# Attention and quantized FFN over a layer-normed input on 8 cores: four column-slab buffers, own buffers for the first query group, row statistics at the end of a tile, first weights by plain loads

## The chip, the cores and the metric

The kernel runs as one program on the 8 cores of one Trainium2 chip; every core has its own rows and never talks to another one. The time is device microseconds of the slowest core, from the launch's own measurement. A profile of one execution gives, for each core, the span from its first to its last instruction and the clock that TensorE was granted. All rows below are of core 4, the slowest of the profiled execution.

## The reference, cut to what matters

```python
x  = embedded                                   # [4, 4096, 2048] float32
xn = layernorm(x)                               # per row, eps 1e-5
# attention, causal, one head
K, Q, V = xn @ Wk.T, xn @ Wq.T, xn @ Wv.T       # each weight [2048, 2048]
scores  = where(causal, Q @ K.T / sqrt(2048), -inf)
att     = round((softmax(scores) @ V) * 10000) / 10000
# FFN, int8 fake quantization: value -> round(value / s) * s, s = max|.| / 127
xq = fake_quant(xn, per row)
kq = fake_quant(kernel, per column)             # kernel [2048, 2048]
y  = relu(xq @ kq + fake_quant(bias))
ffn = fake_quant(y, per row)
return x + att + ffn
```

## The kernel before, in words

**Who does what.** Two cores share one of the four batches. Of its 32 blocks of 128 rows, a core owns every second one (`xo`, 16 blocks, 2048 rows: the queries) and also reads the others (`xe`), because keys and values need all 4096 rows. All five engines run hand-written programs; the order on every engine is the order of the code, and semaphores are the only link. DMAs are issued by SP (plain, float32 to float32 or bf16 to bf16), by ACT (stores) and by POOL (those that also convert a type: float32 to bf16, int8 to bf16).

**The stages on TensorE.** A unit is 16 accumulating matmuls of 128x512.
1. M = Wq^T Wk, eight passes of eight units (line 303 for the first pass, line 321 for the rest). The first pass needs `WQ[0]` and the first half of `WK` (`w0_loaded0` to `3`, one semaphore for each quarter of the contraction); each later pass needs its `WQ[a]`.
2. Q' = xc M for the own rows, xc being the rows less their mean, transposed: 64 units, line 341, four row groups n of 16 units. Between the units the FFN kernel is quantized, one slab z of 128 columns for every four units (a quarter): SP loads the slab into `FR` (`fk_load`, line 1057), DVE takes column maxima (`fk_max`, L717), TensorE transposes them (L270), DVE works out the scale, TensorE spreads it (L274), DVE multiplies (L737), ACT rounds to int8 (`nk_round`, L541), POOL stores the slab (`nk_out`). `FR` has two buffers, so `fk_load(z)` waits for `nk_round(z-2)`. In the last four quarters ACT also starts on the other core's rows: `row_sums` and `row_norm`, lines 494 to 509.
3. The FFN: 16 row tiles of four units, line 365, tiles 0 and 1 interleaved. A tile needs `NXB` (two halves, int8 rows read back as bf16), all of `NK`, and free PSUM banks: DVE evicts each unit (L800), then works off the tile (`y_tile`: bias, row maximum, scale), ACT applies relu and rounds (L578). `row_scales(20 + i)` for the other rows stands in `y_tile(i)` ahead of the bias. After unit (i, k=1) of tiles 0, 4, 8, 12 TensorE spreads the means of four of the other blocks (`spread_other_mu`, L293); ACT copies them (`MUO`, L594), POOL subtracts them (`XCo`, L1021) and stores the result as keys (`xcT_d`).
4. Scores by query group g = 0 to 3 (L413), P x xn (L432). Key blocks `KR` and xn blocks `XR` share one ring of three buffers, whose uses are listed by `ring_uses()`; SP issues them in that order (`use_load`), the query blocks `QB` between them (`q_load`).
5. The product with Wv, 64 units (L461), the sum with x and the FFN's part, and the stores.

**What sets the order around the change.** SP works off one list: items (row blocks into the ring `RG` of four), in the Q' stage alternating with `fk_load(z)`, later `use_load`. A wait in it holds all behind it. POOL's list in the Q' stage is, for each z: `xt_store(z+4)`, `nk_out(z)`, and `nxb_load` and `nk_load` at fixed z. `SLABS` gives the order of the column slabs; slabs 8 to 11 come first.

## Time and profile before

| what | value |
|---|---|
| median of 3 runs (lowest to highest) | 1551.65 us (1550.71 to 1552.73) |
| the profiled execution, its own time | 1547.36 us |
| its span on the slowest core (core 4) | 1545.8 us |
| spans of the 8 cores | 1529.5 to 1545.8 us |
| matmul, elementwise and other work: busy share of PE, DVE, ACT, POOL | 91%, 41%, 35%, 10% |
| mean granted TensorE clock, core 4 | 0.968 of full speed |
| chain that ended last: PE, DMA, ACT, DVE | 73%, 13%, 6%, 3% |

The span is what the instructions of core 4 take from first to last; the profiled execution's own time is 1.6 us more, and the median of the runs another 4.3 us. TensorE is busy for nine tenths of the span, so the time lies in its matmuls, in the gaps between them, and in stretches in which it is granted a lower clock.

### The profile page before, as it was taken

The page shows a single profiled execution, that of the slowest core. Times are in us where ns is not written, and L with a number is a line of the kernel's source. Part 1 is how long each engine was busy: PE and PEld are TensorE (multiplying, and loading weights), DVE is VectorE, ACT ScalarE, POOL GpSimd, SP SyncE. Part 2 cuts the span into 40 slices and gives each one's busy share as a digit, 9 for nine tenths or more (in the row PEclk, how much of TensorE's full clock was granted, in tenths as well). Part 3 has the DMA queues.
Part 4 walks back from the last instruction along what each step waited for, and adds up shares of the span by engine and source line. Part 5 has one row for each costly group of instructions (what it writes and reads, how often), then busy time and mean ns, then how long its engine had stood idle before and what let it go on. Part 6 is the DMA issues. An engine that isn't in the chain of part 4 may idle for free.

```text
span 1545.8 us, 18507 instructions; the slowest of 8 cores (1529.5 to 1545.8 us)
## 1 busy us (share of the span) xinstructions
PE 1413.3 (91%) x6830; PEld 672.6 (44%) x6945; DVE 630.0 (41%) x820; ACT 538.9 (35%) x602; POOL 147.8 (10%) x135
## 2 busy tenths in 40 slices
PE   5899999988897749799997979999999999999998
PEld 2344444443443324344443534554455544444443
DVE  0045865656562224666564514414332111043333
ACT  0245764444455542665411130230023110143333
POOL 3000001010110103264340000000000000000000
PEclk9999999999999879899998999999999999999999
DMA  9997787786755773697958495675566998459642
GB/s 145 172 220 189 230 237 218 223 254 231 218 176 185 231 262 109 238 323 257 302 187 279 137 280 184 203 256 187 184 208 219 317 328 303 183 159 309 223 172 91
DMA packets 94360, 341.20 MB, mean 221 GB/s; under 512 B 7712, under 2 KB 48960, under 8 KB 69440
## 3 DMA queue, kind: packets, MB, share of 16 engines
q1 hardware_dynamic: 33120, 245.58, 49.1%
q0 software_dynamic: 14000, 56.66, 14.4%
q10 hardware_dynamic: 47152, 37.77, 7.5%
q8 instruction: 57, 0.93, 0.2%
q14 instruction: 31, 0.25, 0.1%
HBM read 268.70 MB, written 77.61 MB: 224 GB/s over the span
## 4 chain that ended last, share of the span: by engine, by line
PE 73%; DMA 13%; ACT 6%; DVE 3%; issue 3%; POOL 0%; ACTq 0%; another core or an unknown queue 0%; DVEq 0%; SPq 0%; POOLq 0%
PE pspool L432 14%; PE pspool L413 14%; PE pspool L461 14%; PE pspool L365 12%; PE pspool L321 11%; PE pspool L341 5%; DMA FR<-fker 5%; DMA WQ<-wq 3%; ACT NKS L541 3%; DMA KR<-xcT_d 2%; DMA xn_d<-XN 1%; DMA NXB0b<-nxT_d 1%; DVE U L819 1%; ACT XN L498 1%; ACT XN L494 1%
## 5 line engine op out<-in xcount | busy, mean ns | idle before, releaser
L341 PE MATMUL pspool<-XC,M 128*128 128x512 bf16 x1002 | 238.0, 395 | 1.5 <-issue 0.4
L461 PE MATMUL pspool<-WV,PXB 128*128 128x512 bf16 x1003 | 220.1, 379 | 2.0 <-ACT PXS L640 0.9
L321 PE MATMUL pspool<-WK,WQ 128*128 128x512 bf16 x878 | 194.6, 381 | 6.7 <-DMA WQ<-wq 4.4
L413 PE MATMUL pspool<-KR,QBe 128*128 128x512 bf16 (+1 forms) x909 | 191.0, 370 | 6.8 <-DMA KR<-xcT_d 5.8
L341 PEld LDWEIGHTS pspool<-XC,M 128*128 128x128 bf16 x1024 | 103.2, 101 | 124.2 <-issue 19.2
L461 PEld LDWEIGHTS pspool<-WV,PXB 128*128 128x128 bf16 x1024 | 100.1, 98 | 121.9 <-issue 1.3
L432 PE MATMUL pspool<-PTb,XR 128*128 128x512 bf16 (+3 forms) x752 | 146.2, 352 | 0.7
L413 PEld LDWEIGHTS pspool<-KR,QBe 128*128 128x128 bf16 x928 | 91.1, 98 | 106.3 <-issue 8.1
L321 PEld LDWEIGHTS pspool<-WK,WQ 128*128 128x128 bf16 x896 | 88.0, 98 | 112.9 <-issue 8.9
L620 ACT ACTIVATE PB<-SRall,TMP,SQ 128x1024 bf16<-128x1024 f32 (+3 forms) x40 | 44.3, 1109 | 204.9 <-DVE TMP L854 192.3
L640 ACT ACTIVATE PXS<-pspool 128x512 bf16<-128x512 f32 x64 | 38.1, 595 | 212.2 <-PE pspool L432 180.6
L432 PEld LDWEIGHTS pspool<-PTb,XR 128*128 128x128 bf16 x768 | 72.0, 98 | 70.7
L651 ACT ACTIVATE V<-pspool,cst,LS 128x512 f32<-128x512 f32 x64 | 49.6, 779 | 138.7 <-PE pspool L461 122.4
L432 PE MATMUL pspool<-PTa,XR 128*128 128x512 bf16 (+3 forms) x500 | 92.5, 338 | 5.1 <-ACT PXS L640 4.7
L507 ACT ACTIVATE XN<-RG,ST 128x2048 bf16<-128x2048 f32 x32 | 66.8, 2088 | 84.7 <-DVE ST L711 76.1
L867 DVE TENSOR_TENSOR SRall<-pspool,RB 128x512 f32<-128x512 f32 x56 | 38.7, 691 | 139.8 <-PE pspool L413 137.8
L924 DVE SCALAR_TENSOR_TENSOR RES<-V,RES 128x2048 f32<-128x2048 f32 x15 | 34.4, 2292 | 145.1 <-ACT V L659 144.6
L1021 POOL TENSOR_TENSOR XCo<-RG,MUO 128x2048 bf16<-128x2048 f32 x16 | 73.6, 4602 | 125.2 <-ACT MUO L594 106.1
L365 PE MATMUL pspool<-NK,NXB0a 128*128 128x512 bf16 x256 | 62.1, 387 | 22.4 <-DMA NXB0b<-nxT_d 22.4
L800 DVE TENSOR_TENSOR U<-pspool,SKB 128x512 f32<-128x512 f32 x64 | 42.7, 689 | 93.9 <-PE pspool L365 93.6
L682 DVE TENSOR_REDUCE TMP<-RG 128x1 f32<-128x2048 f32 x16 | 36.4, 2278 | 88.9 <-DMA RG<-xo 88.9
L717 DVE TENSOR_REDUCE MSK<-FR 128x128 f32<-128x2048 f32 x16 | 36.6, 2285 | 75.8 <-DMA FR<-fker 75.8
(120 smaller groups left out, 1427.1 us busy)
## 6 DMA issues: line engine op xcount, KB each, us to landing
KR<-xcT_d SPq DMA_DIRECT2D x20, 2048.0 KB, 10.8
RG<-xo SPq DMA_DIRECT2D x16, 1024.0 KB, 8.4
xn_d<-XN ACTq DMA_DIRECT2D x32, 512.0 KB, 9.9
RG<-xoT SPq DMA_DIRECT2D x16, 1024.0 KB, 9.5
FR<-fker SPq DMA_DIRECT2D x16, 1024.0 KB, 6.3
RG<-xe SPq DMA_DIRECT2D x16, 1024.0 KB, 8.5
RG<-xeT SPq DMA_DIRECT2D x16, 1024.0 KB, 10.0
WS<-wv SPq DMA_DIRECT2D x16, 1024.0 KB, 16.6
```

Of the source, the lines that this page charges most:

```text
L321: i = p.matmul(bank(b), WQ[a][:, c, 128 * t:128 * t + 128], WK[:, h, c, 512 * n:512 * n + 512], start=(c == 0), stop=(c == 15))
L341: i = p.matmul(bank(b), Mt[k // 8][:, k % 8, c, :], XC[n % 2][:, c, :], start=(c == 0), stop=(c == 15))
L365: j = p.matmul(bank((x + 6) % 7), NXB[n % 2][c // 8][:, c % 8, 128 * t:128 * t + 128], NK[:, 4 * k:4 * k + 4, c, :], start=(c == 0), stop= ...
L413: i = p.matmul(o, QB[g][:, c, 128 * t:128 * t + 128], mv, start=(c == 0), stop=(c == 15))
L432: i = p.matmul(bank(b)[:, 128 * t:512], XR[n % 3][:, k, 128 * (u % 2):128 * (u % 2) + 128], PT[g % 2][:, k, 128 * t:512], start=(m == 0), ...
L461: j = p.matmul(bank(x % 8), PXB[g % 2][:, c, 128 * t:128 * t + 128], WV[:, k, c, :], start=(c == 0), stop=(c == 15))
L507: a.activation(XN[k], RG[it % 4], AF.Identity, scale=ST[:, tt, 0:1], bias=ST[:, tt, 3:4]).then_inc(s_xn, 1)
L541: a.activation(NKS[z % 2], x.rearrange("p (f c) -> p c f", c=16), AF.Copy).then_inc(s_nk, 1)
L620: a.activation(PB[x % 4][:, 0:w], SRall[:, o:o + w], AF.Exp, bias=TMP[:, 28 + t:29 + t], scale=SQ[:, i:i + 1], accum_out=LP[:, i, j:j + 1] ...
L651: a.activation(V[i % 4][:, 512 * k:512 * k + 512], bank(x % 8), AF.Identity, scale=LS[:, i:i + 1], bias=CMAG).then_inc(s_v, 1)
L800: v.tensor_tensor(U[i % 2][:, 512 * f:512 * f + 512], bank((x + 6) % 7), SKB[:, 512 * f:512 * f + 512], op=ALU.mult).then_inc(s_u, 1)
L1021: g.tensor_tensor(XCo[m % 2], RG[it % 4].rearrange("p (c e) -> p c e", c=4), MUO[n % 2].rearrange("p (o e) -> p o e", o=1).to_broadcast([1 ...
```

## The change

1. **First weights.** The first quarter of the first pass's weights (3 of 12 loads, 3 MB in float32) is no longer converted by POOL's DMA but loaded plain by SP into the `RG` buffers, and converted by ACT (one piece) and DVE (two pieces). `wq` for the later passes is laid out by column halves, with a semaphore for each half, so that a pass starts with the first half.
2. **Four slab buffers.** `FR` gets two more buffers, in the place of `WQ[2]` (free after unit 40 of M). `FB` says which slab goes where: slabs 13 and 15 both use the buffer of slab 11, because `FR[0]` is given up early to `NXB0b`. `fk_load(z)` waits for the slab that last used its buffer, and the first two loads go out ahead, inside the items. Slabs are taken in their natural order; 0 to 11 are stored and read back, 12 to 15 go straight to `NK`.
3. **`NXB0b` and `NXB1`.** The second half of `NXB0` is loaded after `nk_out(10)` instead of after `nk_load(7)`; both halves of `NXB1` are loaded at POOL's item m = 1, behind the first `XCo`, instead of ahead of it.
4. **FFN row statistics.** `row_scales(20 + i)` moves to the end of `y_tile(i)`; `spread_other_mu` of tiles 4, 8 and 12 stands after the unit with k = 3 instead of k = 1; that of tile 0 stays where it was.
5. **First query group.** Its eight xn blocks get buffers of their own (`XR0`, 0.5 MB each, where `NK` was), leave the ring, and are loaded among the key blocks of group 1. `QBo` is loaded after the third use (the first key block of group 1) and waits only for the last relu; the waits for the FFN's stores move to DVE (first eviction into `PTb`) and to the last stage's loads.

```diff
-    for g, kind in ((0, 'S'), (1, 'S'), (0, 'X'), (2, 'S'), (1, 'X'), (3, 'S'), (2, 'X'), (3, 'X')):
+    for g, kind in ((0, 'S'), (1, 'S'), (2, 'S'), (1, 'X'), (3, 'S'), (2, 'X'), (3, 'X')):
...
-SLABS = [8, 9, 10, 11, 0, 1, 2, 3, 4, 5, 6, 7, 12, 13, 14, 15]
+FB = [2, 3, 0, 1] * 3 + [2, 1, 3, 1]
...
-        FR = [at(f"FR{i}", 96 + 8 * i, [E]) for i in range(2)]
+        FR = [at(f"FR{i}", o, [E]) for i, o in enumerate((96, 104, 32, 40))]
...
+        XR0 = [at(f"XR0{h}", 36 + 4 * h if h < 7 else 0, [8, 256], BF16) for h in range(8)]
...
                 for c in range(16):
-                    if c % 4 == 0:
+                    if c == 0:
+                        p.wait_ge(s_c0a, 1)
+                        p.wait_ge(s_c0d, 1)
+                    elif c == 2:
+                        p.wait_ge(s_c0d, 2)
+                    elif c % 4 == 0:
                         p.wait_ge(s_w0[c // 4], 48)
...
-                    if h == 0:
-                        p.wait_ge(s_wq[a], 32)
                     for t in range(4):
+                        if h == 0 and t % 2 == 0:
+                            p.wait_ge(s_wq[2 * a + t // 2], 16)
...
-                        for z in range(4 * k, min(4 * k + 4, 8)):
+                        for z in range(4 * k, min(4 * k + 4, 12)):
                             p.wait_ge(s_nkl[z], 16)
...
-                    if k == 1 and i % 4 == 0:
+                    if i % 4 == 0 and k == (1 if i == 0 else 3):
                         spread_other_mu(n)
...
+                a.wait_ge(s_h0[0], 16)
+                a.activation(WK[:, 0, 0:2, :].rearrange("p c e -> p (c e)"), RG[0], AF.Copy).then_inc(s_c0a, 1)
                 a.wait_ge(s_cst, 3)
...
+                v.wait_ge(s_h0[1], 16)
+                v.tensor_copy(WQ0[:, 0:4, :].rearrange("p c e -> p (c e)"), RG[1]).then_inc(s_c0d, 1)
+                v.wait_ge(s_h0[2], 16)
+                v.tensor_copy(WK[:, 0, 2:4, :].rearrange("p c e -> p (c e)"), RG[2]).then_inc(s_c0d, 1)
...
-                    if i < 12:
-                        row_scales(20 + i)
...
                     v.reciprocal(TMP[:, 24 + k:25 + k], TMP[:, 21:22]).then_inc(s_ry, 1)
+                    if i < 12:
+                        row_scales(20 + i)
...
+                    if g == 1 and q == 0:
+                        for j in range(2):
+                            v.wait_ge(s_nyst[j], 128)
+                            v.wait_ge(s_xos[j], 256)
...
                     nk_out(z)
+                    if z == 10:
+                        nxb_load(0, 1)
                     if z == 12:
-                        for y in range(3):
+                        for y in (0, 1, 2, 8):
                             nk_load(y)
...
-                for h in range(2):
-                    nxb_load(1, h)
...
-                    if m in (5, 9):
+                    if m in (1, 5, 9):
...
                 def fk_load(z):
-                    if z < 2:
-                        sp.wait_ge(s_m, 64)
-                    else:
-                        sp.wait_ge(s_nk, z - 1)
+                    b = FB[z]
+                    if b in FB[:z]:
+                        sp.wait_ge(s_nk, z - FB[:z][::-1].index(b))
+                    else:
+                        sp.wait_ge(s_m, 40 if b >= 2 else 64)
...
                     elif h == 1:
-                        for j in range(2):
-                            sp.wait_ge(s_nyst[j], 128)
-                            sp.wait_ge(s_xos[j], 256)
+                        sp.wait_ge(s_ny, 16)
...
-                    if n == 1:
+                    if n == 2:
                         q_load(1)
+                    if n in (3, 4):
+                        for h in range(4 * n - 12, 4 * n - 8):
+                            xr0_load(h)
```

`FB[:z][::-1].index(b)` counts back to the slab that last used the buffer, so `fk_load(13)` waits for `nk_round(11)` and `fk_load(15)` for `nk_round(13)`; every other one waits for a slab four or more back.

**POOL, end of the Q' stage**, from `nk_out(10)` (the store `nk_d<-NKS`) on; `NK<-nk_d` are the slabs read back. Before:

```order
L975 DMA nk_d<-NKS_57 128x2048
L951 DMA nxT_d<-NXS_56 128x2048
L955 DMA xcT_d<-XC_54 2048x1x256 x2
L975 DMA nk_d<-NKS_58 128x2048
L982 DMA NK<-NKS_57 128x2048
L988 DMA NK<-nk_d 128x2048 x3
L982 DMA NK<-NKS_58 128x2048
L988 DMA NK<-nk_d 128x2048 x4
L982 DMA NK<-NKS_57 128x2048
L988 DMA NK<-nk_d 128x2048
L969 DMA NXB0b<-nxT_d 128x4096
```

Now:

```order
L1000 DMA nk_d<-NKS_57 128x2048
L995 DMA NXB0b<-nxT_d 128x4096
L977 DMA nxT_d<-NXS_56 128x2048
L981 DMA xcT_d<-XC_54 2048x1x256 x2
L1000 DMA nk_d<-NKS_58 128x2048
L1005 DMA NK<-NKS_57 128x2048
L1013 DMA NK<-nk_d 128x2048 x4
L1005 DMA NK<-NKS_58 128x2048
L1013 DMA NK<-nk_d 128x2048 x4
L1005 DMA NK<-NKS_57 128x2048
L1013 DMA NK<-nk_d 128x2048 x4
L1005 DMA NK<-NKS_58 128x2048
```

`NXB0b` has gone from behind the last read-back slab to ahead of the last row store `nxT_d<-NXS`, and the last group of read-backs is four slabs instead of one.

**POOL, start of the FFN**, from `nk_out(15)` on. Before:

```order
L982 DMA NK<-NKS_58 128x2048
L969 DMA NXB1a<-nxT_d 128x4096
L969 DMA NXB1b<-nxT_d 128x4096
L1021 TENSOR_TENSOR XCo_75<-RG_78,MUO_72 128x2048
L1026 DMA xcT_d<-XCo_75 128x4x256 x2
L1021 TENSOR_TENSOR XCo_76<-RG_80,MUO_72 128x2048
```

Now:

```order
L1005 DMA NK<-NKS_58 128x2048
L1046 TENSOR_TENSOR XCo_77<-RG_80,MUO_74 128x2048
L1051 DMA xcT_d<-XCo_77 128x4x256 x2
L995 DMA NXB1a<-nxT_d 128x4096
L995 DMA NXB1b<-nxT_d 128x4096
L1046 TENSOR_TENSOR XCo_78<-RG_82,MUO_74 128x2048
```

The two `NXB1` loads have gone from ahead of the first `XCo` to behind it and its two stores.

**SP, scores of groups 0 and 1**, from the load of the second key block on (`KR` key blocks, `RB` their scale rows, `QBo` and `QBe` the query blocks of groups 1 and 2, `XR0` in the second list's numbers XR00 to XR03 the xn blocks of group 0). Before:

```order
L1090 DMA KR1_84<-xcT_d 128x8192
L1108 DMA RB1_102<-r_d 128x512
L1074 DMA QBo_96<-q_d 128x8192
L1090 DMA KR2_85<-xcT_d 128x8192
L1108 DMA RB0_101<-r_d 128x512
L1090 DMA KR0_83<-xcT_d 128x8192
L1108 DMA RB1_102<-r_d 128x512
L1074 DMA QBe_95<-q_d 128x8192
L1090 DMA KR1_84<-xcT_d 128x8192
L1108 DMA RB0_101<-r_d 128x512
L1090 DMA KR2_85<-xcT_d 128x8192
L1108 DMA RB1_102<-r_d 128x512
```

Now:

```order
L1114 DMA KR2_87<-xcT_d 128x8192
L1138 DMA RB0_111<-r_d 128x512
L1098 DMA QBo_106<-q_d 128x8192
L1114 DMA KR0_85<-xcT_d 128x8192
L1138 DMA RB1_112<-r_d 128x512
L1128 DMA XR00_91<-xn_d 128x2048
L1128 DMA XR01_92<-xn_d 128x2048
L1128 DMA XR02_93<-xn_d 128x2048
L1128 DMA XR03_94<-xn_d 128x2048
L1098 DMA QBe_105<-q_d 128x8192
L1114 DMA KR1_86<-xcT_d 128x8192
L1138 DMA RB0_111<-r_d 128x512
```

The key block ahead of `QBo` is new there; four of the eight xn blocks now stand between the key blocks of group 1, where before all eight came after the last of them.

## Rows read from the trace of the kernel before

**Rows 1.** Waits of TensorE, core 4, whole span: total us, times, longest.

```profile
PE pspool L270 <- DVE MSK L717: 39.0, 12, 6.9
...
PE pspool L413 <- DMA KR<-xcT_d: 15.6, 2, 9.8
```

**Rows 2.** Windows, core 4: start:end, length, busy by engine, PEclk, DMA share, GB/s.

```profile
16.40:57.80 41.40, 31.40 (x127) 13.06 (x130) 0.00 (x0) 5.31 (x9) 0.00 (x0) 0.96 1.03 166
...
256.00:544.30 288.30, 247.76 (x1100) 115.62 (x1120) 146.45 (x127) 134.33 (x118) 27.50 (x42) 0.93 0.68 219
...
1139.00:1320.00 181.00, 179.11 (x998) 91.63 (x1015) 33.27 (x42) 34.14 (x56) 0.00 (x0) 1.00 0.88 293
```

**Rows 3.** Timeline, PE and ACT, start: start us, us, engine, line, [idle before <-releaser].

```profile
51.99 1.28 ACT L518 ACT_TABLE_LOAD   x1 [51.99 <-PE pspool L303]
...
53.29 4.03 ACT L518 ACTIVATE M<-pspool 128x512 bf16<-128x512 f32 x8
...
57.78 74.37 PE L321 MATMUL pspool<-WK,WQ 128*128 128x512 bf16 x329 [4.36 <-DMA WQ<-wq]
```

**Rows 4.** DMA landing of the four row-block loads issued at 70.09 to 71.4 us.

```profile
DMA to landing us min/median/max: 14.6/24.1/32.8
```

**Rows 5.** Timeline of TensorE, Q' stage.

```profile
265.18 0.30 PE L270 MATMUL pspool<-identf,MSK 128*128 128x128 f32 x1
...
279.35 0.27 PE L270 MATMUL pspool<-identf,MSK 128*128 128x128 f32 x1
...
460.73 7.07 PE L341 MATMUL pspool<-XC,M 128*128 128x512 bf16 x31
...
491.40 0.33 PE L270 MATMUL pspool<-identf,MSK 128*128 128x128 f32 x1 [5.23 <-DVE MSK L717]
```

**Rows 6.** Chain that ended last, 455 to 580 us: start us, us, what.

```profile
462.56 10.77 DMA nxT_d<-NXS
...
473.41 2.01 ACT XN L494 x2
...
482.47 6.22 DMA FR<-fker
```

**Rows 7.** Timeline of ACT and PE, and a DMA issue (KB, us to landing), Q' to FFN.

```profile
546.78 1.10 ACT L560 ACTIVATE QO<-pspool 128x512 bf16<-128x512 f32 x2
...
NK<-nk_d POOLq DMA_DIRECT2D x8, 512.0 KB, 10.1
...
566.67 3.54 PE L365 MATMUL pspool<-NK,NXB0a 128*128 128x512 bf16 x8 [22.38 <-DMA NXB0b<-nxT_d]
```

**Rows 8.** Timeline in the FFN, one costly group, DMA issues at 655:690 and 480:560.

```profile
601.09 0.60 ACT L594 ACTIVATE MUO<-pspool 128x512 f32<-128x512 f32 x1 [0.66 <-ACT XN L507]
...
603.63 2.00 ACT L578 ACTIVATE NYS<-U,TMP 128x2048 int8<-128x2048 f32 x1 [1.95 <-DVE TMP L826]
...
L1021 POOL TENSOR_TENSOR XCo<-RG,MUO 128x2048 bf16<-128x2048 f32 x16 | 73.6, 4602 | 125.2 <-ACT MUO L594 106.1
...
624.46 1.89 PE L365 MATMUL pspool<-NK,NXB1a 128*128 128x512 bf16 x8
...
642.36 2.04 PE L293 MATMUL pspool<-identf,ST 128*128 128x128 f32 x8 [10.82 <-DVE ST L711]
...
NXB0b<-nxT_d POOLq DMA_DIRECT2D x1, 1024.0 KB, 11.4
...
NXB1b<-nxT_d POOLq DMA_DIRECT2D x1, 1024.0 KB, 21.0
```

**Rows 9.** Timeline of SP and PE, scores, and a DMA issue at 805:840 us.

```profile
820.24 0.32 SPq L1108 DMA_DIRECT2D RB<-r_d  x1
...
834.36 13.14 PE L413 MATMUL pspool<-KR,QBo 128*128 128x512 bf16 x47 [9.80 <-DMA KR<-xcT_d]
...
915.14 74.22 PE L413 MATMUL pspool<-KR,QBe 128*128 128x512 bf16 x345 [5.76 <-DMA KR<-xcT_d]
...
QBo<-q_d SPq DMA_DIRECT2D x1, 2048.0 KB, 9.4
```

118 lines of the change are left out of this document (72 added, 46 removed).

## The prediction, as it was put on record

> **What bounds the kernel now.** I read the waits of TensorE first, then the windows, the timeline of its engine around each wait, and the chain that ended last. TensorE is busy for 91% of the span, and its waits end on five things. Four slab maxima a group hold it in the Q' stage, 39.0 us in 12 waits [rows 1]; the start of the FFN waits 22.4 us for `NXB0b` [rows 7]; one spread waits 10.8 us for row statistics [rows 8]; the scores wait 15.6 us in two places for loads [rows 1, 9]; pass 1 of M waits 4.4 us for its weights [rows 3]. A wait costs more than itself, since the granted clock falls in it: 0.93 on average in the Q' stage, 1.00 where the work is unbroken [rows 2], and the first eight matmuls after the long wait take 3.54 us, 0.44 each, against 0.22 in an unbroken stretch (7.07 us for 32, of which the record shows 31) [rows 5, 7].
>
> All sums are against the profiled execution, 1547.4 us (span 1545.8). The median of the runs is 4.3 us higher, and so is the forecast.
>
> **First weights: -3 us.** While the first pass runs the DMA engines are full, share 1.03 [rows 2], and a plain load moves the same float32 bytes as a converting one. So the last quarter of the pass's weights lands when it did, and the pass ends when it did; an early first matmul is worth nothing. What goes is the 4.4 us wait at 57.78, as pass 1 now starts on half of `WQ[1]`. Next in line is the eviction: pass 1 needs five units evicted, ACT starts them at 53.29 and does eight in 4.03, so the fifth is out at 55.8, and the table load of 1.28 ahead of them [rows 3] is now done at the first conversion: 54.6. That is 3.1 earlier. Bounds: 5 if the early loads also fill the queue's slow first microseconds, a loss of 2 if they come late (rival C).
>
> **Q' stage, four slab buffers: -32 us.** From the transpose at 265.18 to the next at 279.35 a quarter without waits takes 14.17 us [rows 5]. Sixteen are 226.7; with 39.0 of waits that is 265.7 of the window's 288.3 [rows 2]. The other 22.6 are the three spreads of the group means, about 5 (an estimate from 2.04 for eight such matmuls at the lower clock, rows 8), and the clock, 17.5, or 1.5 for each of the 12 waits. Now `fk_load(z)` goes out a quarter or more ahead for all slabs but 13 and 15, so a load of 6 us [rows 6] is hidden even at twice that; DVE and ACT each have some 14 us of work or less in a quarter, so I expect ten of the 12 waits gone.
>
> Two stay. Slab 13 waits for `nk_round(11)`, and that stands behind `row_sums(16)`, which waits for the last row store. Counted from the start of quarter 12 (460.73, rows 5), the store went out at 1.8 and landed 10.8 later; `row_sums` began at 12.7; the slab load went out 9.1 after it (473.41 to 482.47) and took 6.2; the transpose followed 2.7 after the landing (491.40) [rows 5, 6]. But `NXB0b` now stands ahead of that store in POOL's queue: half a microsecond of issue and 1 MB ahead in the same rings. Nothing shows two such in a row; I take 5 for it, half of the 11.4 that such a load takes by itself [rows 8], with bounds 0.5 and 11. So the store lands at 18, the load goes out at 27, lands at 33, and the transpose comes at 36. It is due at 14.17 + 7.1 = 21.3: a wait of 14.8. Slab 15 waits for `nk_round(13)` with the old chain, 5.2 [rows 5]. With 4 for the clock: 226.7 + 5 + 14.8 + 5.2 + 4 = 255.7, against 288.3. Bounds: 38 (no cost of `NXB0b`), 20 (below, A).
>
> **Start of the FFN: -14 us.** `NXB0b` lands some 40 us before it is needed. Late next is the last eviction of Q', over at 547.9 or 3.6 after the last matmul, and then, for the third unit, slabs 6 and 7: `nk_round(14)` ended at 546.8, two or three POOL issues bring that to 4.2, landing 10.1 later at 14.3 after the last matmul [rows 7]. TensorE would be there at 4 + 9 = 13. So about 5 us of waits instead of 22.4. Four 1 MB row loads go out at the same moment, and four read-backs instead of one; I add 3: -14. Bounds: 17, and 6 if the read-backs take 21.0 like the load in rows 8.
>
> **FFN: -12 us, +2 us.** With the statistics behind the tile's own work, relu(i) no longer waits for `row_sums`, and the spread of tile 4, two units later, finds block 23 long done: 10.8 [rows 8] and 1.5 of clock go. The tile's chain costs DVE nothing extra. But `MUO` waits for `row_norm(20)`, which now follows all of tile 0: relu(0) started at 603.63, `MUO` at 601.09 with `row_norm` just ahead [rows 8], so `MUO` moves from 34.4 to about 39.8 after the start of the FFN (566.67). `XCo` takes 4.6 and its two stores 2.2 of issue; the `NXB1` loads, now behind them, go out by 47.6 and land 11.4 later, at 59.0. Tile 4 started at 57.8 (624.46). A new wait of 1 to 2 us: I take 2. Bounds 0 and 10 (21.0 instead of 11.4).
>
> **Scores: -10 us.** `QBo` now waits behind the `RB` load that went out at 820.24, and takes 9.4: it lands at 830.0, with its key block long there, against 834.36 [rows 9]: -4.3. The 5.8 before 915.14 [rows 9] goes, because group 2's key blocks no longer queue behind the xn blocks, and 1.5 of clock. Against it, 2 MB of xn blocks and 2 MB of `QBe` now stand ahead of group 1's third key block. At some 270 GB/s (an estimate: two loads of 2 MB, issued from 818, were in when TensorE went on at 834.36) it lands about when it is needed, 28 us after the start of the group: +1.5. Bounds: 15 and 4.
>
> **Sum:** -3 - 32 - 14 - 12.3 + 2 - 10 = -69.3: 1478.1 for the profiled execution, **1482** for the median.
>
> **Rivals.**
> A. *The slab loads were not all of it.* All 12 waits end on the same DVE maximum, and behind it may stand ACT: in the last four quarters it has row sums, a norm, a rounding and four evictions, close to 14 us. If these keep 3 us a quarter and the `NXB0b` queue costs its full 11, the stage gives 18 instead of 32: 1496. For it: the chain there runs through ACT more than DMA [rows 6]. Against: the first eight quarters have none of that work.
> B. *Loads late in the FFN and the scores.* The moved transfers all start when many others do: read-backs +8, `NXB1` +8, key blocks +3: 1501.
> C. *The first quarter comes late.* Four plain 1 MB loads beside POOL's queue took 14.6 to 32.8 us to land [rows 4]. At that pace the three first ones land at 16, 22 and 28, TensorE starts at 23 instead of 16.4, is held again at 29, and its other 112 matmuls at 0.22 end at 54.5, after the 53.4 of before. The gain of 3 is gone: 1485. The Trainium skill (DMA: Bandwidth & Descriptors, Issuing engines are not separate DMA queues) says that DMAs of SP, ACT and POOL run on the same 16 engines and interleave; by that rule, C. Rows 4 bear it out for later loads; at the start SP is first, with nothing queued ahead.
> D. *Better.* `NXB0b` costs the store nothing (a wait of 9 instead of 15), tile 4 and the key blocks do not wait, and the last four quarters run clean: 1470.
> E. *Slower than before: the clock.* Price 0.22 us for each matmul granted the lower of the two levels (1.2 instead of 2.4 GHz). It decides the sign once some 315 more matmuls of the Q' stage, the FFN and the scores than today get it, 69.3 / 0.22. For it: the clock falls around waits, and one wait grows from 5 to 15 us. Against it: 998 matmuls at 1.00 with hardly a wait [rows 2], which is what the stages become. If it held through half of Q', 512 matmuls, it would be 113 us: 1595.
>
> That the change does not do what it says is excluded by the order of instructions shown.
>
> **How the numbers follow.** Forecast 0.54, A 0.15, B 0.12, C 0.06, D 0.10, E 0.03. From D to A and B together with the bounds: 1467 to 1505. About 0.2% is what a measurement of this kernel can tell from no change; only E comes near or beyond it, so faster 0.97, same 0.01, slower 0.02.
>
> **What would show it.** Pass 1 starts 2 to 4 us earlier on an ACT eviction. The slab transposes of quarters 1 to 12 have no wait, those of 13 and 15 have 9 to 20 and about 5, and the Q' window has a clock of 0.97 or more. The gap before the FFN is 4 to 9 us and ends on ACT or `NK`, not on `NXB0b`. No wait at the spread of tile 4, a short one at tile 4's first unit on `NXB1`. Group 1 starts on `QBo`; no wait between group 0's product and group 2's scores. Wrong would be: waits of 3 us or more in most quarters (A), a wait above 8 us at tile 4 (B), pass 1 no earlier (C), or a mean clock below 0.968 (E).

## The result, and where the time went

The changed kernel takes **1514.06 us** (median of 4 runs, 1513.03 to 1516.35) against 1552.19 us before on the same chip (1550.71 to 1554.16): a ratio of **0.9756, 95% interval 0.9739 to 0.9772**. Forecast were 1482, range 1467 to 1505. It is faster, but by 38 us and not by 69, and outside the range. The profiled execution took 1516.35 us, span 1514.8, slowest again core 4; before, 1547.4 and 1545.8. So 31.0 us of span are to be found. In some executions of any of these kernels the cores of one die or of both are granted a lower clock and take longer: times, ratios and intervals here leave such executions out, and means over cores leave out such cores (two in `e1` and `e4`, four in `e3`, all in `e8`).

The stages of core 4 after the change, from the windows of its trace (start:end, length, busy time by engine, PEclk, DMA share, GB/s): M from its second pass, the Q' stage, the FFN, groups 0 and 1 of the scores, and the rest up to the product with Wv.

```profile
54.96:258.58 203.62, 195.94 (x894) 89.84 (x913) 111.74 (x201) 109.20 (x141) 2.19 (x4) 0.98 0.87 214
258.58:511.10 252.52, 234.97 (x1099) 113.69 (x1119) 143.28 (x126) 134.31 (x118) 28.55 (x44) 0.97 0.81 245
515.27:780.67 265.40, 234.75 (x1058) 106.28 (x1059) 140.37 (x180) 117.17 (x106) 102.85 (x59) 0.93 0.76 246
780.67:884.60 103.93, 87.08 (x512) 47.23 (x521) 44.52 (x90) 24.98 (x41) 0.00 (x0) 0.95 0.79 262
884.60:1288.50 403.90, 399.94 (x2143) 201.07 (x2184) 114.50 (x181) 63.16 (x105) 0.00 (x0) 1.00 0.71 232
```

The Q' window answers to that of [rows 2]: 288.3 us at a clock of 0.93 became 252.5 at 0.97. The FFN has the lowest clock of all now, 0.93 (0.96 before). The waits of TensorE on core 4, longest in total first:

```profile
PE pspool L313 <- DVE WQ L778: 16.7, 1, 16.7
PE pspool L275 <- DVE MSK L735: 16.3, 2, 10.1
PE pspool L384 <- ACT MUO L612: 12.3, 1, 12.3
PE pspool L376 <- DMA NXB1b<-nxT_d: 10.3, 1, 10.3
PE pspool L424 <- DMA QBo<-q_d: 8.7, 1, 8.7
PE pspool L332 <- ACT M L534: 8.0, 2, 6.7
PE pspool L448 <- ACT PXS L658: 7.3, 4, 5.5
PE pspool L376 <- DMA NK<-nk_d: 7.0, 1, 7.0
```

Twelve slab waits became two [rows 1], the 22.4 us for `NXB0b` and the 10.8 us spread are gone [rows 7, 8], and three waits of 7 to 12 us (for `MUO`, `NXB1b` and `NK`) stand in the FFN where there was none; the 8.7 us for `QBo` stand where `KR` had waited 9.8 [rows 9]. One core in one execution is little to judge waits by, so I take stage lengths from TensorE's timeline of every core (from the first matmul of a stage to that of the next) and average the eight cores. A second pair of profiles, both kernels on another chip (`b1` and `a1` below), stands beside it:

| stage | forecast | core 4 | mean of 8 | second chip, mean of 8 |
|---|---|---|---|---|
| start of pass 1 of M | -3 | -2.8 | 57.9 to 53.8: -4.1 | 57.1 to 53.9: -3.2 |
| rest of M | 0 | +5.2 | 198.1 to 205.2: +7.1 | 197.7 to 202.6: +4.9 |
| Q' | -32 | -35.4 | 285.8 to 250.9: -34.9 | 286.4 to 252.7: -33.7 |
| gap, end of Q' to FFN | (a) | -18.4 | 20.5 to 3.9: -16.6 | 22.6 to 4.1: -18.5 |
| FFN | (a) | +25.0 | 238.6 to 255.0: +16.4 | 238.2 to 251.2: +13.0 |
| groups 0 and 1 | -10 | -4.1 | 105.9 to 102.8: -3.1 | 106.0 to 103.0: -3.0 |
| rest | 0 | -0.5 | -2.1 | -2.5 |

(a) The forecast had -14 for the start of the FFN, a wait for the read-backs in it included, and -10.3 for the FFN. On core 4 the former is -18.4 + 7.0 = -11.4, and the FFN without that wait is **+18.0**.

**Start and M.** TensorE and ScalarE on core 4, the end of pass 0 and a place in pass 2, from the timeline (start us, us, engine, line, operation, [idle before <-releaser]):

```profile
54.96 7.28 PE L332 MATMUL pspool<-WK,WQ 128*128 128x512 bf16 x32 [1.28 <-ACT M L534]
...
105.22 0.39 ACTq L525 DMA_DIRECT2D xn_d<-XN  x1
...
130.93 2.09 ACT L523 ACTIVATE XN<-RG,ST 128x2048 bf16<-128x2048 f32 x1 [13.96 <-DMA xn_d<-XN]
...
134.37 91.51 PE L332 MATMUL pspool<-WK,WQ 128*128 128x512 bf16 x408 [6.73 <-ACT M L534]
```

The same place in the kernel before:

```profile
109.73 0.43 ACTq L509 DMA_DIRECT2D xn_d<-XN  x1
...
130.07 2.10 ACT L507 ACTIVATE XN<-RG,ST 128x2048 bf16<-128x2048 f32 x1 [8.59 <-DMA xn_d<-XN]
...
133.52 89.95 PE L321 MATMUL pspool<-WK,WQ 128*128 128x512 bf16 x408 [1.37 <-ACT M L518]
```

Pass 1 starts 2.8 us earlier, as forecast [rows 3]. But ScalarE, which evicts M in the gaps between row norms, waits 13.96 us for a store issued at 105.22, and TensorE waits 6.7 us for ScalarE. In the kernel before the same store went out at 109.73 and ended the same wait at 130.07. What comes earlier waits longer: on all eight cores of both kernels this store landed 0.9 to 3.0 us after the last of POOL's `WK` loads (issued by 15 us, in by 125 to 131), whether it went out at 109.0 to 110.6 (before) or at 102.5 to 107.9 (now). Both kernels hold TensorE at the same matmul, the 330th from pass 1 on, so the 2.8 us are gone there. On top, it goes on 0.85 us later (134.37 for 133.52), and the same 408 matmuls take 91.51 us instead of 89.95, all of it in the first eight (3.3 us for 1.7, at a granted clock of 0.53 in the window of 134.4 to 137.8). That is the whole +5.2 of the table.

**FFN.** The three long waits, and the matmuls behind them:

```profile
531.04 3.57 PE L376 MATMUL pspool<-NK,NXB0a 128*128 128x512 bf16 x8 [7.02 <-DMA NK<-nk_d]
...
593.60 3.57 PE L376 MATMUL pspool<-NK,NXB1a 128*128 128x512 bf16 x8 [10.27 <-DMA NXB1b<-nxT_d]
596.97 2.59 PE L376 MATMUL pspool<-NK,NXB1b 128*128 128x512 bf16 x8
599.39 1.89 PE L376 MATMUL pspool<-NK,NXB1a 128*128 128x512 bf16 x8
...
743.59 0.37 PE L384 MATMUL pspool<-identf,RC 128*32 128x128 f32 x1 [12.35 <-ACT MUO L612]
743.76 3.62 PE L376 MATMUL pspool<-NK,NXB1a 128*128 128x512 bf16 x8
747.17 2.58 PE L376 MATMUL pspool<-NK,NXB1b 128*128 128x512 bf16 x8
749.59 1.89 PE L376 MATMUL pspool<-NK,NXB1a 128*128 128x512 bf16 x8
751.31 1.89 PE L376 MATMUL pspool<-NK,NXB1b 128*128 128x512 bf16 x8
```

The 12.35 us is the one that no step of the prediction had. The transposition of the row scales r at tile 13 needs PSUM bank 7, and so ScalarE's copy of the fourth MU row out of it. ScalarE and SP just before:

```profile
709.71 0.33 SPq L1098 DMA_DIRECT2D QBe<-q_d  x1
710.34 0.51 SPq L1114 DMA_DIRECT2D KR<-xcT_d  x1
710.96 11.10 SPq L1075 DMA_DIRECT2D RG<-xeT  x3
...
711.55 2.00 ACT L596 ACTIVATE NYS<-U,TMP 128x2048 int8<-128x2048 f32 x1 [6.75 <-DMA ny_d<-NYS]
711.62 0.34 ACTq L600 DMA_DIRECT2D ny_d<-NYS  x1
...
740.96 2.00 ACT L596 ACTIVATE NYS<-U,TMP 128x2048 int8<-128x2048 f32 x1 [19.83 <-DMA ny_d<-NYS]
741.03 0.34 ACTq L600 DMA_DIRECT2D ny_d<-NYS  x1
742.87 0.58 ACT L612 ACTIVATE MUO<-pspool 128x512 f32<-128x512 f32 x1
```

The relu of tile 11, at 740.96, may only overwrite its buffer when the store of tile 9 is done. That store went out at 711.62, within 2 us behind SP's loads of 2 MB, 2 MB and 1 MB, with two more of 1 MB from 721 us on, and took 29 us; the median of the 16 such stores is 9.3. The MU row stood behind the relu in ScalarE's order. The Trainium skill (DMA: Bandwidth & Descriptors, Issuing engines are not separate DMA queues) says that transfers started by ScalarE, SP and GpSimd share the same 16 engines and interleave; the 29 us beside 7 MB of SP's loads agree.

### The profile page after: what moved, and what is told of

The parts are those of the page before. It is cut to its first block, busy times and chain, and to the rows that moved or that the text cites. A ratio compares the mean times of both kernels' runs of the same rounds, so it can differ in the third digit from the quotient of the medians.

```text
span 1514.8 us, 18543 instructions; the slowest of 8 cores (1490.9 to 1514.8 us)
## 1 busy us (share of the span) xinstructions
PE 1405.0 (93%) x6830; PEld 671.5 (44%) x6945; DVE 633.4 (42%) x822; ACT 541.2 (36%) x603; POOL 147.4 (10%) x136
## 4 chain that ended last, share of the span: by engine, by line
PE 76%; DMA 14%; ACT 4%; DVE 3%; issue 2%; POOL 0%; ACTq 0%; DVEq 0%; SPq 0%; POOLq 0%
PE pspool L477 15%; PE pspool L424 14%; PE pspool L448 14%; PE pspool L332 11%; PE pspool L352 11%; PE pspool L376 9%; DMA ny_d<-NYS 5%; DMA WK<-wk 3%; DMA xn_d<-XN 2%; DMA NK<-nk_d 1%; ACT NKS L557 1%; ACT XN L523 1%; PE pspool L399 1%; DMA FR<-fker 1%; DMA QBo<-q_d 1%
## 5 line engine op out<-in xcount | busy, mean ns | idle before, releaser
L352 PE MATMUL pspool<-XC,M 128*128 128x512 bf16 x1002 | 227.6, 383 | 1.2
L332 PEld LDWEIGHTS pspool<-WK,WQ 128*128 128x128 bf16 x896 | 87.9, 98 | 115.2 <-issue 11.1
L534 ACT ACTIVATE M<-pspool 128x512 bf16<-128x512 f32 x64 | 37.1, 601 | 117.0 <-PE pspool L332 64.8
L376 PE MATMUL pspool<-NK,NXB1a 128*128 128x512 bf16 x256 | 63.9, 395 | 10.3 <-DMA NXB1b<-nxT_d 10.3
## 6 DMA issues: line engine op xcount, KB each, us to landing
WS<-wv SPq DMA_DIRECT2D x16, 1024.0 KB, 16.4
```

What stands on the lines that cost most here:

```text
L332: i = p.matmul(bank(b), w, WK[:, h, c, 512 * n:512 * n + 512], start=(c == 0), stop=(c == 15))
L352: i = p.matmul(bank(b), Mt[k // 8][:, k % 8, c, :], XC[n % 2][:, c, :], start=(c == 0), stop=(c == 15))
L376: j = p.matmul(bank((x + 6) % 7), NXB[n % 2][c // 8][:, c % 8, 128 * t:128 * t + 128], NK[:, 4 * k:4 * k + 4, c, :], start=(c == 0), stop= ...
```

## The experiments

Each kernel is the changed one with the edit shown. Ratios are to the kernel before, timed beside it on the same chip; "mean" is over the cores of the profiled execution. The kernels were run on several chips: `e1` to `e4` on one, `b1`, `a1`, `e5` and `e6` on a second, `e7` to `e9` and `c1` on a third, `e10`, `e11`, `c2` and `c3` on a fourth, `e12` and `c4` on a fifth.

| run | time, us | ratio (95%) | FFN, mean | TensorE's waits in the FFN, mean: NK, NXB1b, MUO, spreads |
|---|---|---|---|---|
| changed, first profile | 1514.06 | 0.9756 (0.9739 to 0.9772) | 255.0 | 5.2, 7.0, 5.1, 3.3 |
| `a1` changed again | 1508.81 | 0.9757 (0.9719 to 0.9794) | 251.2 | 6.2, 5.2, 0.8, 5.3 |
| `e1` first weights by casts | 1509.25 | 0.9744 (0.9710 to 0.9779) | 251.0 | 5.5, 8.2, 2.3, 2.7 |
| `e2` r a tile later | 1498.45 | 0.9685 (0.9664 to 0.9706) | 249.3 | 5.8, 7.6, 0, 3.1 |
| `e4` two slab buffers | 1587.75 | 1.0225 (1.0183 to 1.0267) | 247.2 | 0, 6.9, 4.4, 4.7 |
| `e5` row block 1 early | 1500.21 | 0.9692 (0.9670 to 0.9714) | 244.6 | 4.7, 0, 2.0, 5.6 |
| `e6` read-backs early | 1499.98 | 0.9688 (0.9666 to 0.9710) | 245.9 | 0.5, 7.9, 3.0, 3.6 |
| `e7` statistics first | 1503.17 | 0.9686 (0.9671 to 0.9701) | 249.5 | 6.5, 0, 0.2, 11.1 |
| `e10` four store buffers | 1500.68 | 0.9670 (0.9650 to 0.9690) | 246.1 | 5.1, 6.9, 0, 2.1 |
| `e12` store at once | 1505.92 | 0.9694 (0.9629 to 0.9759) | 252.0 | 7.0, 10.1, 2.4, 1.7 |
| `c1` edits of e2, e3, e5, e6, e8 | 1495.79 | 0.9627 (0.9605 to 0.9649) | 237.3 | 0, 0, 0, 7.9 |
| `c2` edits of e2, e3, e5, e6, e10, e11 | 1486.66 | 0.9570 (0.9555 to 0.9585) | 234.1 | 0, 0, 0, 4.5 |
| `c3` as c2, statistics first | 1488.82 | 0.9585 (0.9570 to 0.9600) | 237.9 | 0, 0, 0, 9.3 |
| `c4` as c2, store at once | 1488.56 | 0.9571 (0.9513 to 0.9629) | 237.2 | 0, 0, 0, 7.4 |

`e9` and `e11` are told below. `e3` has a single time, 1500.14 us, and no ratio; `e8` has 0.9804 (0.9737 to 0.9870) from times of 1510.96, 1511.19 and 1533.44 us, too far apart for a verdict. The name of `c2` says seven edits; its listing has six. The table leaves out waits for `NXB0b`, which `c2` has of 5.9 and 8.1 us on two cores (1.8 in the mean), `c4` of 0.7, `e5` of 0.5 and `c1` of 0.2 in the mean.

**The kernel before and the changed one, on one chip.**

> The kernel before, once more, for its profile on the same chip as the changed kernel beside it. Theory (the change lengthens the FFN): its FFN is 10 us or more shorter than that of the changed kernel on the same cores, 230 to 241 against 245 to 266, and its Q' stage 285 to 291 us. Rival (the difference of 25 us in the FFN was one of chips): the two differ by under 5 us.

> The changed kernel itself, once more, so that the kernels beside it are compared with it on one chip. The three variants run so far had an FFN of 245 to 252 us on cores 0 and 4 where the first profile of the changed kernel had 259.7 and 265.4. Theory (the long waits of the FFN are those of the code, and their length differs from chip to chip and run to run with the landing times): the FFN shows the same waits in the same places (NK, NXB1b, the transposition of r), 245 to 266 us in all, and the time is 1505 to 1516. Rival (the first profile was particular to that chip): here the transposition of r waits for nothing on any core.

The kernel before again: 1548.67 us, 1.0002 (0.9988 to 1.0017). The FFN is 238.2 us before and 251.2 after: the change lengthens it, by 13 us here and 16 there. The place of the long waits holds, their length does not: the copy of `MUO` was late on six cores of the first profile (up to 13.8 us) and on four here (up to 2.9).

**What the first weights are worth.**

```diff
-a.activation(WK[:, 0, 0:2, :].rearrange("p c e -> p (c e)"), RG[0], AF.Copy).then_inc(s_c0a, 1)
...
-v.tensor_copy(WQ0[:, 0:4, :].rearrange("p c e -> p (c e)"), RG[1]).then_inc(s_c0d, 1)
...
-v.tensor_copy(WK[:, 0, 2:4, :].rearrange("p c e -> p (c e)"), RG[2]).then_inc(s_c0d, 1)
...
-for j in range(1, 4):
+for j in range(4):
     g.dma_start(out=WQ0[:, 4 * j:4 * j + 4, :].rearrange("p c e -> p (c e)"),
...
```

> The changed kernel with its first weights again loaded by POOL's casting transfers, as before the change; all else stays. Theory (the start's gain was given back): pass 1 of M starts at 57 to 58 us instead of 54.96, the wait of TensorE at 134 us (6.73 us on ScalarE's eviction, which stood behind the store xn_d<-XN landing at 130.9) shrinks to 1 to 4 us, and Q' starts within 1 us of the changed kernel's 258.6. The time is the changed kernel's within 1.5 us: 1512.5 to 1516, 0.975 to 0.977 of the kernel before. Rival (the start's gain is real and the wait at 134 us has nothing to do with it): Q' starts 2.8 us later, at 261.4, and the time is 1517 or more, 0.9775.

It fell out otherwise than either theory: with the casting loads back, pass 1 starts at 54.5 us in the mean, and in `e2`, `e3` and `e4` on the same chip, with plain loads, at 53.0 to 53.5; Q' starts at 257.1 and at 256.1 to 256.5. So the plain loads gain 1 to 1.5 us there, no more than the cores differ among themselves, and the ratios do not part the two. The rest of the start's gain must come from the other edit there, the second weights in halves:

```diff
-if h == 0 and t % 2 == 0:
-    p.wait_ge(s_wq[2 * a + t // 2], 16)
+if h == 0 and t == 0:
+    p.wait_ge(s_wq[2 * a], 16)
+    p.wait_ge(s_wq[2 * a + 1], 16)
```

> The changed kernel with pass 1 of M waiting for both halves of its weights (WQ1) instead of the first, all else as changed. Theory (half weights, not plain loads, are what starts pass 1 earlier, and M gives it back at the row stores): pass 1 starts at 56 to 58 us instead of 53.9 in the mean, the waits on ScalarE's evictions in M fall from 6 to 8 us to about 3, and Q' starts at the same time within 1 us (256.5 to 259). Rival (what starts early ends early): Q' starts 2.5 to 4 us later than in the changed kernel.

Pass 1 starts at 57.8 us in the mean and waits 4.4 us for `WQ` again. `c1` and `e7`, on the same chip and with the changed kernel's M, are the ones to compare with: there it starts at 53.9, TensorE waits 8.8 and 9.3 us for evictions of M where it waits 1.8 here, and Q' starts at 259.0 and 259.3, here at 256.1. Time 1511.03, 0.9731 (0.9713 to 0.9749). So the halves give the early start, as the theory says, and M gives back more than that: pass 1 comes 4 us earlier and Q' 3 us later. `a1`, on another chip, has Q' at 256.5 and its kernel before, `b1`, at 254.8.

**What the slab buffers are worth.**

```diff
-FB = [2, 3, 0, 1] * 3 + [2, 1, 3, 1]
+FB = [0, 1] * 8
...
-    g.wait_ge(s_nk, 11)
+    g.wait_ge(s_nk, 15)
...
-if z == 10:
-    nxb_load(0, 1)
...
 if z == 14:
     for y in (6, 7, 10, 11):
         nk_load(y)
+    nxb_load(0, 1)
```

> The changed kernel with two slab buffers (FR0 and FR1) again instead of four, and the second half of the first row block (NXB0b) loaded behind the last slab, as it must be then; slabs keep the order 0 to 15 and every other part of the change stays. Theory: the four buffers carry the Q' stage, so it goes from 252.7 to 285 to 290 us, and the FFN gives back part, 265 falling to 240 to 250, since its transfers and those of Q' no longer follow each other without a gap (the read-backs, NXB1b and the store behind the wait of 12.3 us). Time 1530 to 1545, 0.986 to 0.995 of the kernel before. Rival (the FFN's waits have nothing to do with when Q' ends): the FFN stays at 262 to 268 us and the time is 1547 to 1552, 0.997 to 1.0.

The ratio of 1.0225 is 4.8% over the changed kernel's, more than either side said. TensorE on core 4 (total us, times, longest):

```profile
PE pspool L275 <- DVE MSK L735: 43.1, 13, 6.5
PE pspool L376 <- DMA NXB0b<-nxT_d: 30.0, 1, 30.0
```

On the six cores Q' takes 296.3 us (forecast for it 285 to 290), and the gap before the FFN 29.7, which my expectation had left out. So the buffers carry both gains, 45 us and 26 us of a kernel in this order. Both are more than the change itself brought (35 and 17). That the order 0 to 15 with its twelve read-backs suits two buffers worse than the old order did would explain it; it was not run apart. The FFN is 247.2 us beside 249.3 (`e2`) and 251.0 (`e1`) on the same chip: my idea that it suffers because Q' ends without gaps has at most 2 to 4 us in it.

**The wait at the transposition of r.**

```diff
-if k == 1 and i == 13:
+if k == 1 and i == 14:
     p.wait_ge(s_rc, 1)
...
-if i == 14:
+if i == 15:
     a.wait_ge(s_xst[1], 256)
```

> The changed kernel with TensorE's transposition of the row scales r moved from tile 13 to tile 14 of the FFN, and ScalarE's copy of it one tile on. Theory: the wait of 12.3 us at that transposition (for the copy of the fourth MU row, which ScalarE did only after a relu that waited 19.8 us for the store of tile 9) goes to under 1 us, since the copy is long done when tile 14 comes at about 743; nothing takes its place, and the first score matmul starts 10 to 12 us earlier, at 769 to 771. Time 1502 to 1505, 0.968 to 0.970 of the kernel before. Rival (ScalarE's late relu would hold TensorE anyway): the wait reappears at the FFN matmuls of tiles 13 and 14 as one on VectorE's evictions or as a wait for the row scales at the first scores, and the time stays within 3 us of 1514.

The wait is gone on all cores and the time falls by 0.7%, though the mean FFN hardly does: the wait hits some cores, and the slowest core sets the time.

```diff
     item_load(n)
-    if ITEMS[n] == ('xo', 12):
-        q_load(0)
-        use_load(0)
+q_load(0)
+use_load(0)
```

> The changed kernel with the loads of the first query block (QBe, 2 MB) and the first key block (KR, 2 MB) issued by SP behind the last four loads of the other rows, at about 722 us instead of 709.7. Theory (this burst slows the store of tile 9, 29.3 us to landing): the store lands in about 20 us, ScalarE's relu of tile 11 comes some 9 us earlier, and the wait of 12.3 us at the transposition of r shrinks to 3 us or less; both loads still land before the first score matmul. Time 1504 to 1507, 0.969 to 0.971 of the kernel before. Rival (stores take this long whatever the loads do): the store takes 26 us or more, the wait stays over 8 us, and the time is within 3 us of 1514 or above it, by a wait for KR or QBe at the first scores.

No core waits for `MUO`. On core 4 the relus now read:

```profile
704.29 0.34 ACTq L600 DMA_DIRECT2D ny_d<-NYS  x1
...
714.84 2.00 ACT L596 ACTIVATE NYS<-U,TMP 128x2048 int8<-128x2048 f32 x1 [0.66 <-ACT XN L523]
714.91 0.41 ACTq L600 DMA_DIRECT2D ny_d<-NYS  x1
...
719.99 0.60 ACT L612 ACTIVATE MUO<-pspool 128x512 f32<-128x512 f32 x1 [3.15 <-PE pspool L298]
738.87 2.00 ACT L596 ACTIVATE NYS<-U,TMP 128x2048 int8<-128x2048 f32 x1 [18.28 <-DMA ny_d<-NYS]
```

The store of tile 9, issued at 704.29, is in after 7.9 us. The burst, now at 715 us, meets the store of tile 10, which takes 23.9 us, and the long wait comes one relu later, when the MU row is through. So the burst does slow the store beside it; what decides is whether a needed copy stands behind.

**The two loads that land late.**

```diff
+for h in range(2):
+    nxb_load(1, h)
 for m in range(16):
...
-    if m in (1, 5, 9):
+    if m in (5, 9):
```

> The changed kernel with the loads of row block 1 (NXB1a, NXB1b) issued by POOL at the end of the Q' stage, ahead of its first XCo, as before the change; all else stays. Theory (the wait of 10.3 us for NXB1b at tile 4 is the price of standing behind XCo(0) and its two stores): they are issued at about 517 us instead of 572.9, land by 560, and the wait goes; of its 10 us some 2 come back in the wait for NK or for NXB0. Time 6 to 10 us below the changed kernel's in this call (0.993 to 0.996 of it). Rival (the DMA after the Q' stage is full, so the load only moves the wait): the waits for NK<-nk_d and QO grow by 5 us or more, and the time is within 3 us of the changed kernel's.

```diff
 if z == 13:
-    for y in (3, 4, 5, 9):
+    for y in (3, 4, 5, 9, 6, 7):
         nk_load(y)
 if z == 14:
-    for y in (6, 7, 10, 11):
+    for y in (10, 11):
         nk_load(y)
```

> The changed kernel with the read-backs of slabs 6 and 7 issued by POOL ahead of its wait for slab 14's bytes instead of behind it; all else stays. Theory (the wait of 5 to 12 us for NK<-nk_d in the first FFN units is that of these two, issued at 514.6 and landing 15 us later): they are issued some 15 us earlier, by 500, and the wait goes to under 1 us, with 0 to 2 us coming back at NXB1b. Time 4 to 8 us below the changed kernel's in this call. Rival (slabs 10 and 11, issued last, end the same wait or one right behind it): the wait stays at 4 us or more, now for slabs 10 and 11, and the time is within 3 us.

Both waits go (5.2 to 0 and 6.2 to 0.5 us in the mean), the FFN shrinks by 6.6 and 5.3 us, and each ratio lies 0.65 to 0.7% below `a1`'s. Neither rival shows, though part of the gain comes back: in `e6` the wait for `NXB1b` is 7.9 us for 5.2 and that for `MUO` 3.0 for 0.8, and in `e5` one core waits 13.0 us for `MUO`.

**The row statistics at the end of a tile.**

```diff
-if i % 4 == 0 and k == (1 if i == 0 else 3):
+if i % 4 == 0 and k == 1:
     spread_other_mu(n)
...
-if i == 12:
+if i < 12:
+    row_scales(20 + i)
+if i == 11:
     v.tensor_copy(RC.rearrange("p (s o k) -> p s o k", o=2, k=2),
...
-if i < 12:
-    row_scales(20 + i)
```

> The changed kernel with the row statistics of the FFN again ahead of the tile's own bias step on VectorE and the spread of tiles 4, 8 and 12 again at the second unit. Theory (this part removes the wait of 9 to 11 us at the spread of tile 4, and puts the fourth MU row two units later, where ScalarE's relu on a late store catches it): the wait at the spread is back with 8 us or more in the mean over the cores, the wait at the transposition of r is gone or under 1 us, NXB1b waits about as before, and the time is 1 to 6 us above the changed kernel's 1514, 0.976 to 0.980. Rival (this part is worth nothing): time 0.974 to 0.976, the spread's wait being taken over by NXB1b's.

(The copy of r, `RC`, moves with them to the place that it had before the change.) Against both: without this part the kernel is faster, by 0.7%. The spreads wait 11.1 us again, but `NXB1b` and `MUO` no longer. For `NXB1b` the reason is the first MU row: with `row_scales(20)` early again it is copied 42.9 us after the start of the FFN in the mean, in the changed kernel at 47.9 (`a1` 49.2), and the loads behind it go out 5 us earlier and take 12.3 us for 17.5 (15.3). For `MUO` ScalarE tells why: in the mean it waits 24 us for `ny_d<-NYS` in the FFN before the change, 42 to 46 in the changed kernel, 27.6 here. Its waits for VectorE's row maximum (counted to the last relu) go the other way: 67 us before, 24 to 27 in the changed kernel, 67 here. So with the statistics last a relu is ready earlier, and meets its buffer with the old bytes still on their way.

```diff
+YB = [0, 1, 2, 3] * 3 + [0, 1, 0, 1]
...
-NYS = [at(f"NYS{i}", 64 + 2 * i, [E], I8) for i in range(2)]
+NYS = [at(f"NYS{i}", o, [E], I8) for i, o in enumerate((64, 66, 200, 202))]
```

> The changed kernel with four buffers NYS for the stores of the FFN's rows instead of two (tiles 12 to 15 take the first two again, and the RB loads of the scores wait for the stores of the other two). Theory (ScalarE, in order, is held by relu(i) waiting for the store of tile i-2, and its copies of MU rows and its row sums stand behind): ScalarE's waits for ny_d<-NYS fall from 42 to 46 us in the mean over cores to under 5; the wait at the transposition of r is gone on every core, the waits for row statistics at the spreads fall to under 1.5 us; NXB1b and NK wait as before. FFN 244 to 248 us in the mean instead of 251 to 255; time 1498 to 1506, 0.966 to 0.971 of the kernel before. Rival (the transfers are the limit, not the buffers): ScalarE's waits go over to RG<-xe or xn_d<-XN, the waits of TensorE stay at 20 us in the mean, and the time is 0.973 or more.

As the theory has it: no wait for `ny_d<-NYS` at all, none for `MUO`, FFN 246.1, ratio 0.967. The rival has a part too: ScalarE on core 4 is now stopped twice by the other store (24 us in the mean).

```profile
ACT XN L511 <- DMA xn_d<-XN: 11.2, 1, 11.2
ACT RT L621 <- DMA xn_d<-XN: 11.2, 1, 11.2
```

The second stands at the copy of r, where nothing waits for it. Would an earlier issue do instead?

```diff
 relu(i - 1)
-ny_store(i - 2)
 row_sums(20 + i)
+ny_store(i - 1)
```

> The changed kernel, two store buffers, with the store of tile i issued by ScalarE behind relu(i) and the next row sums instead of behind relu(i+1). Theory (the store is late because it is issued late): it gets 5 to 15 us more to land; ScalarE's waits for ny_d<-NYS fall from 42 to 46 us in the mean to 10 to 25, the wait at the transposition of r is gone or under 2 us on every core, FFN 245 to 249 us, time 1500 to 1507, 0.966 to 0.971 of the kernel before. Rival (two buffers are too few whenever a store takes 20 us or more): the waits stay over 30 us, MUO still waits on some cores, and the time is 0.973 or more.

In the FFN no gain shows. The waits for `ny_d<-NYS` fall to 2.9 us, but ScalarE now waits 20.0 us for `xn_d<-XN` ahead of its row sums (13.7 with four buffers), `MUO` is late on four cores (up to 7.1 us), and the FFN stays at 252.0. The ratio's interval is too wide to say more.

**QBo.**

```diff
 sp.dma_start(out=KR[n % 3], in_=xcT_d[x]).then_inc(s_rg[n % 3], 16)
+if n == 2:
+    q_load(1)
 if n > 0:
     rb_load(g, x)
```

> The changed kernel with QBo issued by SP between the third key block and its RB load, instead of behind that RB load (which waits for scores to be evicted). Theory (QBo is late by its place behind the RB load): it goes out right after the last relu, 5 us earlier, with its key block already under way, and the wait at group 1 falls from 7.5 to 8 us in the mean to 2 to 4; groups 0 and 1 take 97 to 100 us instead of 103; time 0.971 to 0.974. Rival (it is late by the DMA's load, and whatever is issued near it is late too, as the key block was when QBo went ahead of it): the wait stays at 6 us or more and the two groups at 102 or more.

As the theory has it: waits for `QBo` of 2.0 us and for `KR` of 1.8 in the mean, where `e10` on the same chip waits 7.4 for `QBo`; the two groups take 98.0 us instead of 102.2; time 1508.09, 0.9710 (0.9682 to 0.9738). With `QBo` one place further ahead, before the key block (`e8`), it only trades places: in `c1`, which has that edit, `KR` waits 7.4 us.

> The changed kernel with QBo alone issued by SP ahead of the third key block and its RB load. Theory (QBo, 8 us late at group 1, stands in SP's list behind an RB load that waits for the scores): it goes out right after the last relu, some 5 us earlier, the wait falls from 8 to 3 or 4 us in the mean, and the key block now behind it is not late. Groups 0 and 1 take 98 to 101 us instead of 103; time 2 to 5 us less, 0.972 to 0.975. Rival (it lands when the DMA lets it): it takes 5 us longer to land or KR becomes late in its place, and the two groups still take 102 us or more.

**Together.**

> The changed kernel with the edits so far together: the transposition of r a tile later, QBe and the first key block behind the last row loads, row block 1 at the end of the Q' stage, the read-backs of slabs 6 and 7 ahead of slab 14, and QBo issued by SP ahead of the second key block of group 1's list instead of behind that block's RB load. Theory (three late transfers and ScalarE's order are the whole loss in the FFN): over the eight cores the FFN falls from 251 to 255 us in the mean to 234 to 240, with waits only for the row statistics at a spread and at most 2 us elsewhere; groups 0 and 1 of the scores shrink by 3 to 5 us; time 1485 to 1495, 0.958 to 0.965 of the kernel before. Rival (the DMA is full in this stretch, so a load moved ahead makes another late): the sum of the FFN's waits stays over 15 us in the mean, and the time is 1498 or more, 0.967.

> The changed kernel with the transposition of r a tile later, QBe and the first key block behind the last row loads, row block 1 at the end of Q', the read-backs of slabs 6 and 7 ahead of slab 14, QBo ahead of the RB load only, and four store buffers. Theory: FFN 230 to 234 us in the mean (its matmuls are 229 to 230), groups 0 and 1 98 to 100, time 1478 to 1488, 0.952 to 0.959. Rival (the spread's wait of 7.9 us that stood with these edits and two store buffers is one of DVE or of the row loads, not of the stores): it stays over 5 us, FFN 236 or more, time 0.961 or more.

> As the kernel with seven edits beside it, but with the row statistics again ahead of the tile's bias step and the spreads again at the second unit. Theory (the statistics at the end of a tile are worth what was forecast, some 10 us, once stores hold nothing): the spread of tile 4 waits 8 to 11 us in the mean, FFN 240 to 243, time 6 to 10 us above that kernel. Rival (with four store buffers ScalarE's row sums run ahead, so the statistics are early in either order): the spread waits under 3 us, and the two kernels are within 0.2%.

> The kernel with seven edits, but two store buffers and each store issued at once instead of four buffers. Theory (the early issue does most of what the two more buffers do): FFN 234 to 236 us in the mean against 234.1, time 0.957 to 0.960 of the kernel before. Rival (the buffers are needed): FFN 237 us or more as with five edits, time 0.9615 or more.

`c1` takes the FFN to 237.3 and the ratio into the range of its theory; the time is 0.8 us above it, and the groups are not shorter (103.5, `KR` late for `QBo`). `c2` does what its theory says, at the edge for the FFN: 234.1, with the spread still waiting 8.0 to 9.7 us on three cores, groups 98.8, **1486.66 us, a ratio 1.9% below the changed kernel's**, and so the version to keep. It is 0.3% above the forecast's 1482, but it holds edits that the forecast knew nothing of, so this does not make the forecast right. `c3` lies between its theories: the statistics at the end are worth 3.8 us of the FFN once stores hold nothing, and 0.15% of the time, with overlapping intervals. `c4` is 3 us longer in the FFN than `c2`, as its rival has it; the times do not part them.

## Why the prediction was wrong

On core 4 the span fell by 38.3 us less than forecast. The FFN has 28.3 of them, the scores 5.9, the rest of M 5.2 and the start of the FFN 2.6; the Q' stage gave 3.4 more than forecast.

- **First weights, -3.** Right in size and in what ends the wait (-2.8, on ScalarE's eviction). What an early first matmul is worth was not tested, as none came: 16.66 us against 16.41. What failed is the silent step after it, that what starts early ends early. M gave back 5.2 (7.1 and 4.9 in the means), 1.7 to 3 us more than the gain. The rows of M above and `e9` show why: a row store that lands no earlier than before, and slower matmuls behind the longer wait.
- **Q' stage, -32.** -35.4. Ten of twelve waits went, slab 15 waits 6.3 (5.2). Slab 13 waits 10.1 and not 14.8: the row store behind `NXB0b` lands after 10.62 us, where it took 10.77 [rows 6], so the 5 us for `NXB0b` was too much, as in rival D. A (waits of 3 us in most quarters) did not show.

```profile
435.28 10.62 DMA nxT_d<-NXS
...
465.14 0.45 PE L275 MATMUL pspool<-identf,MSK 128*128 128x128 f32 x1 [10.07 <-DVE MSK L735]
...
501.63 0.44 PE L275 MATMUL pspool<-identf,MSK 128*128 128x128 f32 x1 [6.28 <-DVE MSK L735]
```

- **Start of the FFN, -14.** -11.4. The chain is as told, ScalarE 4.0 and then the read-backs 7.0; those took 15 us and not 10.1. `e6` shows that issuing slabs 6 and 7 ahead of slab 14 removes it.
- **FFN, -12 and +2: the step that failed.** +18.0 on core 4, 28.3 off. Worked out: the new wait on `NXB1` 10.3 for 2, +8.3; `MUO` 12.35 for none; the spread 1.0 left, +1.0; and 6.65 for the clock, which is the remainder: TensorE is busy 5.1 us longer with the same matmuls (234.75 for 229.61), where I had taken 1.5 off. On `NXB1` the mechanism was right and the size was not:

```profile
565.39 0.60 ACT L612 ACTIVATE MUO<-pspool 128x512 f32<-128x512 f32 x1 [0.66 <-ACT XN L523]
...
572.86 0.56 POOL L995 DMA_DIRECT2D NXB1a<-nxT_d  x1
573.41 0.57 POOL L995 DMA_DIRECT2D NXB1b<-nxT_d  x1
```

  Counted from the start of the FFN, `MUO` came at 50.1 (forecast 39.8) and tile 4 was due at 68.1 (57.8): both 10 us late, behind the wait for NK. But the load took 20.2 us and not 11.4. I had 21.0 in the rows [rows 8] and kept it for a bound. `MUO` was an error of reasoning: "relu(i) no longer waits for `row_sums`" is true, but I did not ask what relu waits for next. It is the store of tile i-2, and in ScalarE's order the MU row stands behind it (`e2`, `e7`, `e10`).
- **Scores, -10.** -4.1. `QBo` was to land 9.4 us after its issue and took 12.3; it waits 8.75, where `KR` had waited 9.80 [rows 9]. That it is late by its place behind the `RB` load was right (`e11`: -5). The 5.8 us before group 2 is gone, but the waits for ScalarE's `PXS` grew from 4.7 us in all to 7.3, one of them 5.5 us long, while ScalarE waited 4.9 us for its own stores. The own xn buffers were not undone by themselves.
- **The rivals.** B (late loads in the FFN and the scores, 1501) named the read-backs and `NXB1` with 8 us each, right in size for `NXB1` (+8.3) and too much for the read-backs (+2.6), and the key blocks with 3; it lacked `MUO` and M. It had 0.12 beside 0.54 for a forecast that put each landing at the shorter of its rows. A, C and E did not come, and of D only the `NXB0b` part.
